# Graph attention: one-hots of a group built one by one between two lookups, or by one bulk comparison

**Profile.** One profiled execution on the slowest core, in us unless ns is written; L12 is line 12 of the kernel. 1 busy time (PEld: TensorE's weight loads), 2 busy tenths in 40 slices (PEclk: granted clock), 3 DMA queues, 4 the chain that ended last, 5 costly groups with the idle time before them and its releaser, 6 DMA issues.

```text
span 4659.5 us, 50468 instructions
## 1 busy us (share of the span) xinstructions
PE 2426.1 (52%) x13025; PEld 2097.9 (45%) x13026; DVE 1723.2 (37%) x4084; ACT 309.1 (7%) x871; POOL 2832.1 (61%) x2839
## 2 busy tenths in 40 slices
PE   4586665466665466664854447833343333433334
PEld 2476564355653456562444444433333333333333
DVE  5553333233333333336465566422223111322225
ACT  0000000000000000003400002300000000000000
POOL 0567772677771777751077771277775777577770
PEclk7555555555555555556955557855555555555555
DMA  1122220222221222223922224711111111111110
GB/s 29 37 62 52 50 50 17 60 53 51 53 41 34 51 52 52 50 48 139 347 63 51 50 48 184 274 26 26 26 25 25 26 26 26 25 26 26 26 26 9
DMA packets 192065, 273.33 MB, mean 59 GB/s; under 512 B 106161, under 2 KB 107721, under 8 KB 179493
## 3 DMA queue, kind: packets, MB, share of 16 engines
q0 software_dynamic: 90368, 97.84, 12.6%
q1 hardware_dynamic: 101625, 174.55, 11.2%
HBM read 161.45 MB, written 110.73 MB: 58 GB/s over the span
## 4 chain that ended last, share of the span: by engine, by line
POOL 57%; issue 20%; PE 13%; DVE 7%; DMA 2%; POOLq 0%; ACT 0%; SPq 0%; DVEq 0%; ACTq 0%
POOL ring L571 31%; POOL ring L555 26%; PE ps L973 6%; PE ps L927 1%; PE ps L832 1%; PE ps L761 1%; PE ps L751 1%; DVE onehot L1160 0%; DMA gat_nodes<-ends_table 0%; PE ps L870 0%; PE ps L894 0%; PE ps L796 0%; DMA gat_table<-gat_nodes 0%; DMA ring<-gat_table,idx_now 0%; DMA x_table<-x 0%
## 5 line engine op out<-in xcount | busy, mean ns | idle before, releaser
L555 POOL DMA_INDIRECT ring<-gat_table,idx_now x1248 | 1310.5, 1050 | 640.4 <-issue 379.1
L927 PE MATMUL ps<-ring,onehot 128*128 x3328 | 761.1, 424 | 1232.7 <-DMA ring<-x_table,idx_now 659.2
L927 PEld LDWEIGHTS ps<-ring,onehot 128*128 128x128 f32 x3328 | 724.8, 331 | 1271.7 <-issue 1271.7
L571 POOL DMA_INDIRECT ring<-rel_table,idx_now x782 | 748.8, 958 | 602.2 <-ACT idx_now L696 364.8
L571 POOL DMA_INDIRECT ring<-x_table,idx_now x782 | 739.9, 946 | 321.4 <-issue 237.7
L870 PE MATMUL ps<-arena 128*128 128x80 f32 x2496 | 857.4, 447 | 53.8 <-issue 52.4
L870 PEld LDWEIGHTS ps<-arena 128*128 128x128 f32 x2496 | 681.2, 333 | 62.7 <-issue 62.7
L872 PEld LDWEIGHTS ps<-pick_ends,arena 128*88 128x88 f32 x2496 | 516.4, 267 | 0.0
L872 PE MATMUL ps<-pick_ends,arena 128*88 (+1 forms) x2496 | 467.1, 258 | 0.0
L1154 DVE TENSOR_SCALAR onehot<-iota,node_of,count 128x128 f32<-128x128 f32 x832 | 223.6, 371 | 401.6 <-PE ps L927 393.9
L845 PE MATMUL ps<-ident,arena 128*128 128x128 f32 x78 | 37.0, 475 | 537.2 <-ACT arena L664 537.2
(11 more groups left out here) (264 smaller groups left out, 1931.3 us busy)
## 6 DMA issues: line engine op xcount, KB each, us to landing
arena<-node_rows SPq DMA_DIRECT2D x208, 256.0 KB, 3.3
rel_table<-arena SPq DMA_DIRECT2D x48, 1056.0 KB, 4.0
rel_table<-arena SPq DMA_DIRECT2D x48, 1024.0 KB, 3.9
ring<-gat_table,idx_now POOLq DMA_INDIRECT x1248, 2.5
ring<-rel_table,idx_now POOLq DMA_INDIRECT x782, 2.5
ring<-x_table,idx_now POOLq DMA_INDIRECT x782, 2.4
arena<-in_L_gnn_W SPq DMA_DIRECT2D x4, 1040.0 KB, 8.8
gat_nodes<-ends_table SPq DMA_DIRECT2D x3, 1000.0 KB, 5.6
```

The source lines that it names most:

```text
L555: pool.indirect_dma_start(out=ring[:, b, k, :], out_offset=None, in_=gat_table, in_offset=bass.IndirectOffsetOnAxis(ap=idx_now[:, 2 * b + ...
L571: pool.indirect_dma_start(out=rows[:, b * HALF + k, :], out_offset=None, in_=table, in_offset=bass.IndirectOffsetOnAxis(ap=idx_now[:, b, k ...
L927: ins = pe.matmul(flat[:, bass.ds(to[k], D)], onehot[:, q, k, :], rows_flat[:, bass.ds(row[k], D)], start=False, stop=False, skip_group_ch ...
```

**Starting point.**

- time, median of 3 runs: 4658.98 us (4656.03 to 4659.88)
- profiled execution: 4661.26 us, its span 4659.5 us
- POOL busy: 2832.1 us (61%)
- PE busy: 2426.1 us (52%)
- DVE busy: 1723.2 us (37%)
- ACT busy: 309.1 us (7%)
- mean granted TensorE clock: 0.536 of full speed; 0.50 in the attention rounds
- chain that ended last: POOL 57%, issue 20%, PE 13%, DVE 7%, DMA 2%
- of it by line: POOL gathers of line 571 31%, of line 555 (attention) 26%

**Task.**

```python
def gat_layer(x, src, dst, W, a_src, a_dst, b):
    h = (x @ W).reshape(N, H, C)                    # N 3125, H 8, C 8
    alpha_s = jnp.einsum('nhc,hc->nh', h, a_src)
    alpha_d = jnp.einsum('nhc,hc->nh', h, a_dst)
    e = jax.nn.leaky_relu(alpha_s[src] + alpha_d[dst], NEG_SLOPE)
    m = jax.ops.segment_max(e, dst, num_segments=N)
    ex = jnp.exp(e - m[dst])
    denom = jax.ops.segment_sum(ex, dst, num_segments=N)
    alpha = ex / (denom[dst] + 1e-16)
    out = jax.ops.segment_sum(h[src] * alpha[:, :, None], dst, num_segments=N)
    return out.reshape(N, H * C) + b
...
x = _layernorm(x + _L0_gnn_ref(...))   # three attention rounds
x = _layernorm(x + _L1_gnn_ref(...))   # two rounds over 65 relations
x = _layernorm(x + _L2_gnn_ref(...))   # a plain sum over edges
x = _layernorm(x + _L3_gnn_ref(...))   # a weighted sum over edges, two batch norms
```

**Modification.** The bulk comparison of 128 x 2048 elements with two broadcast operands, which stood after the logits, is gone. In its place 16 comparisons of 128 x 128 elements, each with one scalar per partition, stand between the first lookup's reduction (with the `onehot_T` of the next group) and the second's. The wait for the sums of group i-2 moves up with them. The values written are the same.

```diff
                         if not last:
                             nxt = 2 * b + 2 + h
                             turn_hot(r, i * 2 + (2 + h), h, nxt % ROWS, j * 2 + (nxt // ROWS + 1))
+                        if h == 0:
+                            if not first:
+                                r.summed.wait(v, i - 1)
+                            for k in range(RUN):
+                                ins = v.tensor_scalar(edge_hot[:, a, k, :], iota[:], node_sum[:, bass.ds(i * RUN + k, 1)], None,
+                                                      ALU.is_equal)
+                            ins.then_inc(r.hot.sem, 1)
 
                     r.of_dst.wait(v, i * 2 + 2)
...
-                    if not first:
-                        r.summed.wait(v, i - 1)
                     most, ex, exs = (msg[:, a, :, c:c + HEADS] for c in (0, HEADS + D, 2 * HEADS + D))
                     then(v.tensor_tensor(most, logits[:, :, HEADS:], of_dst[:, :, HEADS:], ALU.max))
                     v.tensor_tensor(ex, logits[:, :, 0:HEADS], most, ALU.subtract).then_inc(r.less_max.sem, 1)
                     v.tensor_tensor(exs, of_dst[:, :, HEADS:], most, ALU.subtract).then_inc(r.less_max.sem, 1)
-                    v.tensor_tensor(edge_hot[:, a], iota[:].unsqueeze(1).broadcast_to([P, RUN, P]),
-                                    node_sum[:, bass.ds(i * RUN, RUN)].unsqueeze(2).broadcast_to([P, RUN, P]), ALU.is_equal)                     .then_inc(r.hot.sem, 1)
                     r.exped.wait(v, i + 1)
```

**Outcome.** The kernel now needs 1.2% less time.

The changed kernel takes 4603.35 us (4601.08 to 4607.89, 4 runs) against 4659.43 us: a ratio of 0.9881, 95% interval 0.9863 to 0.9898. It is 56 us faster, 1.2%, and the interval lies clear of 1. The forecast was 91 us less, 4568 us, with a range up to 4602 us: the direction was right and the gain too large.

The account below looks back on a forecast made before the run. GpSimd's gathers, one every 1.25 us, were taken to bound the attention rounds. Per group 1.6 us saved less 0.5 us returned, net 1.1 us x 78 = 86 us, plus some 5 us, gave 4568 us (8 in 10: 4538 to 4602).

Parts of the forecast that it names:

- GpSimd sets the pace, so stretched gathers are the cost: Attention rounds: 16 row gathers per group set the pace; their stretching totals 133 us, 1.7 us in each of 78 groups.
- The bulk comparison holds one gather per group, 1.6 us: Attention groups: the gather starting while the 2.28 us bulk comparison runs is stretched, holding GpSimd back about 1.6 us per group.
- Short one-hots hold nothing: The 16 one-hots, about 3.3 us of VectorE before the second lookup's reduction, leave gathers at 0.94 us; the 1.6 us goes.
- The product gives back 0.5 us per group: The 1.22 us product, until now just behind a released gather, would meet gathers itself and cost 0.5 us per group.
- 5 us from an earlier product at the end of the rounds: At the end of each of three rounds the product starts 1.6 us earlier, saving some 5 us in all.
- The way to a slower kernel, the 16 one-hots acting as one block: In attention groups, one 3.3 us block stalls GpSimd about 2.7 us: 133 us more, 4792 us; slower overall given 0.03.

**Why the prediction had the direction right and the gain too large.**

The main cause: in an attention round GpSimd's gathers set the pace, and a gather that starts while VectorE compares or multiplies two tensors from SBUF is held until about 0.12 us before that work ends. The bulk comparison of 2.28 us held one gather in 74 of 78 groups, 115.3 us in all. Comparisons with a scalar per partition, 16 of them 0.20 us apart, hold a gather only until the one ends in which it starts: 0.13 us at most, 6.5 us in all. But the product of 1.23 us, which had stood in the bulk comparison's lee, now holds gathers for 54.4 us. 115.3 - 6.5 - 54.4 = 54.4 us, of the 56 us measured.

- **GpSimd sets the pace, so stretched gathers are the cost: right.** The attention gathers' busy time fell by 56.2 us (1310.5 to 1254.3), the time by 56 us.
- **The bulk comparison holds one gather per group, 1.6 us: right, slightly oversized.** It is 115.3 us / 78 = 1.48 us; the rest of the stretching, 18 us, lay under other instructions, and 16 us of it stayed. With the one-hots built one by one at their old place the time was 0.9883 of before, as with the whole change (0.9881); with the bulk comparison moved to the new place it was 1.0131. So the form alone made the gain.
- **Short one-hots hold nothing: nearly right.** 0.08 us per group, forecast as 0. In the changed kernel 36 of the 217 gathers that start among them lose 0.10 us or more, each until 0.12 us before the end of its own comparison; the forecast had taken one row of a gather that lost nothing for all. Shortness alone does not do it: 16 comparisons of two tensors, as short and at the same place, gave 4674.0 us, and gathers lost 73.5 us under them.
- **The product gives back 0.5 us per group: the mechanism was right, the size wrong.** This is the step that failed. It measured 54.4 / 78 = 0.70 us. The 0.5 us was a compromise between a random phase (put at 0.6 us; an estimate from the rows, a hold of up to 1.11 us met every 1.25 us, gives 1.11² / 2 / 1.25 = 0.49 us) and the phase read off the old rows (0.1 us). The phase is neither: the product starts a nearly set time after ScalarE's copy of the group's rows, which waits for the last gather to land (copy at 1025.64 us, product at 1038.25 us; 12.6 us in half of the groups, 12.3 to 13.1 us in nearly all), gathers come every 1.25 us, and in 48 of 78 groups one starts 0.10 to 0.12 us behind the product's start, losing 0.99 us, close to the most that it can. In 17 groups it starts 1.03 us behind and loses 0.07 us. Delayed by four dummy one-hots, the product costs 10.8 us in all and the kernel takes 4568.0 us; cut into eight it costs 13.9 us and the kernel takes 4569.7 us. The forecast of 4568 us would have needed one of these. Of the 37 us by which the forecast's 91 us lay above the 54.4 us that the gathers gave, this term has 16; the bulk comparison's has 9, the one-hots' 6 and the next one's 5.
- **5 us from an earlier product at the end of the rounds: wrong, nothing came.** In the last group of a round TensorE is still summing the group before when the product ends. Before, the product ended at 746.41 us, those sums near 746.4 us, and the last group's sums began at 746.88 us, behind ScalarE's copy of the finished ones. After, the product ends at 724.67 us and waits for the same two until 726.76 us. The kernel before, then the changed one:

```profile
745.19 1.22 DVE L1275 TENSOR_TENSOR arena<-ring,arena 128x1024 f32<-128x1024 f32 x1
...
746.88 0.71 PE L870 MATMUL ps<-arena 128*128 128x80 f32 x2 [0.48 <-ACT work L645]
```

```profile
723.44 1.23 DVE L1278 TENSOR_TENSOR arena<-ring,arena 128x1024 f32<-128x1024 f32 x1 [0.48 <-ACT arena L651]
...
726.76 0.71 PE L870 MATMUL ps<-arena 128*128 128x80 f32 x2 [0.48 <-ACT work L645]
```

- Summed, 1.48 - 0.08 - 0.70 = 0.70 us per group stands where 1.1 us had been put, and 0 for 5 us.
- **The way to a slower kernel, the 16 one-hots acting as one block: did not happen.** It is what a run at the same place often does when its instructions read two tensors (a gather held for 1.38 us until the run's end), and that kernel lost the gain (ratio 1.0046).

The Trainium skill, SBUF — State Buffer, section "Who interferes with whom", says that a VectorE instruction with two inputs in SBUF contends with a GpSimd instruction that reads SBUF. The Trainium skill, SBUF — State Buffer, section "Summary: rules for kernel authors", says that the second of the two to issue is blocked until the first finishes. The trace agrees for single instructions: with the bulk comparison moved ahead of the second lookup's reduction, a gather, which reads its row numbers from SBUF, waited 2.03 us under it, and gathers got on 0.12 us before the end of such instructions. In a run of two-tensor instructions a gather often waited longer than for the one it started in, 1.38 us under pieces of 0.21 us.

The Trainium skill, SBUF — State Buffer, section "Who interferes with whom", also holds that two-tensor work was not seen to stall a DMA issued by GpSimd. For these indexed gathers the measurement decides, and it is otherwise: 115 us under the bulk comparison, 54 us under the product.

What stays open: why a run of two-tensor instructions can hold a gather over several of them, while a run of scalar comparisons never held one past the end of a single comparison. A longer scalar comparison, of 0.48 us, also holds a gather to about its own end (in the kernel before with the product in eight):

```profile
1071.26 0.48 DVE L1145 TENSOR_SCALAR onehot_T<-arena,part 128x1024 bf16<-128x1024 bf16 x1
1071.50 1.05 POOL L555 DMA_INDIRECT ring<-gat_table,idx_now  x1 [0.30 <-issue]
```

The gather loses 0.11 us, to 1071.61, and the comparison ends at 1071.74. So a scalar comparison is not free for gathers either, and its length should count; this one is of bf16 and the one-hots are of f32, and a scalar comparison as long as the bulk one was not tried. That the bulk comparison's kind, and not its length alone, made it cost 115 us is therefore not shown.

**What to carry to other kernels.**

Where GpSimd's gathers set the pace, list the VectorE instructions that read two tensors from SBUF, and the longer scalar ones with them, and charge each one that a gather start can meet: its length less the offset and less 0.12 us, with the phase read from the trace, not averaged. Before removing one, look at what stands in its lee, since the next such instruction can inherit the collision. A scalar operand per partition, or a start moved by a third of a microsecond, can be worth more than less work.

**What the runs showed of the hardware beyond what was expected.**

- A run of two-tensor instructions without gaps can hold a gather past the end of the instruction in which it starts: for 1.38 us under 16 pieces of 0.21 us, for 0.37 us under the last two of eight. Under the 16, a gather that started 0.51 us in, amid a piece, waited for that piece alone (0.05 us). Of 93 that started within 0.015 us of a piece's start, 49 were held for 0.56 us or more and the others for at most 0.01 us, and the start time does not tell the two apart. In the kernel with the 16 two-tensor pieces the second gather starts 1.40 us into the run in both of these groups; it takes 2.72 us in one and 0.95 us in the other:

```profile
257.45 3.30 DVE L1260 TENSOR_TENSOR arena<-iota,node_sum 128x128 f32<-128x128 f32 x16
258.85 2.72 POOL L555 DMA_INDIRECT ring<-gat_table,idx_now  x1 [0.30 <-issue]
...
623.22 3.33 DVE L1260 TENSOR_TENSOR arena<-iota,node_sum 128x128 f32<-128x128 f32 x16
...
624.62 0.95 POOL L555 DMA_INDIRECT ring<-gat_table,idx_now  x1 [0.30 <-issue]
```

- Runs of scalar comparisons never did so, at that phase either. In the profiled executions of the eight kernels, attention and later layers together, 291 gathers started within 0.015 us of the start of such a comparison with more behind it, and none lost more than 0.01 us. So the difference between the two kinds of short pieces is not one of phase.
- Only the start of a gather is held. A gather that began 0.12 us ahead of the product ran through it in 1.01 us; it had started under the last of four scalar comparisons, which can account for the 0.07 us above 0.94.
- More work was faster: four useless comparisons per group, 312 in all, took the changed kernel's ratio from 0.9881 to 0.9791.
